# Starting a batch's chain of maxima three messages earlier in a graph attention kernel

### Which function is being tuned?

```python
h_all = jnp.einsum('nf,rof->rno', x, W).reshape(r, n, h, d)
h_src, h_dst = h_all[edge_type, src], h_all[edge_type, dst]
scores = jnp.einsum('ehd,hd->eh', h_src, attn_src) + jnp.einsum('ehd,hd->eh', h_dst, attn_dst)
scores = jnp.where(scores > 0, scores, 0.2 * scores)
amax = jnp.maximum(segment_max(scores, dst), 0.0)
w = jnp.exp(scores - amax[dst])
w = w / (segment_sum(w, dst) + 1e-12)[dst]
out = segment_sum(h_src * w[..., None], dst)      # dst is sorted
x = layernorm(x + out)
```

### What was edited?

On all three engines the parts of the chain are placed three messages earlier. The matmuls of the logits go from message 4 to 1, the copy of the logits and the maxima likewise, carries from 5 to 2, slopes and crossing from 6 to 3, the shift and the exponential from 7 to 4, the turn of the weights from 8 to 5, and the rescaling factors from 9 to 6. No operation is added or removed, and the buffers are the same. The places of `inverse` and `statistics`, of the one-hot rows `dst_rows` and of `pick` stay.

```diff
 # TensorE
                     if b < NB:
-                        if i == 4:
+                        if i == 1:
                             logits(b)
+                        if i == 2:
+                            gather_ends(b)
+                        if i == 3:
+                            spread_open(b)
                         if i == 5:
-                            gather_ends(b)
-                        if i == 6:
-                            spread_open(b)
-                        if i == 8:
                             turn_weights(b)
                             spread_rise(b)
 # ScalarE
                     if b < NB:
+                        if i == 1:
+                            keep_logits(b)
                         if i == 4:
-                            keep_logits(b)
-                        if i == 7:
                             weights(b)
-                        if i == 8:
+                        if i == 5:
                             denominators(b)
-                        if i == 9:
+                        if i == 6:
                             rises(b)
 # VectorE
                     if b < NB:
-                        if i == 4:
+                        if i == 1:
                             maxima(b)
-                        if i == 5:
+                        if i == 2:
                             carries(b)
-                        if i == 6:
+                        if i == 3:
                             slopes(b)
                             crossing(b)
-                        if i == 7:
+                        if i == 4:
                             shifted(b)
```

### Where does the old version spend its time?

The page is one execution under the profiler, slowest core; times in us unless marked ns, Lnnn a source line. Parts: engine busy times, 40 slices in busy tenths (PEclk is TensorE's granted clock), DMA queues, the critical chain, the costliest instruction groups (busy, mean ns, idle before and its releaser), DMA issues.

```text
span 815.8 us, 12377 instructions
## 1 busy us (share of the span) xinstructions
PE 623.4 (76%) x2914; PEld 425.0 (52%) x2914; DVE 493.4 (60%) x1434; ACT 331.0 (41%) x950; POOL 452.4 (55%) x473
## 2 busy tenths in 40 slices
PE   4999999993367869776888688787878886876660
PEld 4788888882244535443554455544545544544330
DVE  4522311111466757984777677777757785876777
ACT  3444444443024334551544334445425453343412
POOL 0100000003777777777777777777777777778243
PEclk9999999996558888997999689997989989999685
DMA  8454574434656665666666666666666666653004
GB/s 287 148 221 185 193 271 179 172 160 137 180 147 175 179 185 140 186 182 165 187 178 155 169 173 190 178 154 173 182 177 178 170 166 172 176 143 93 2 0 157
DMA packets 79170, 135.90 MB, mean 167 GB/s; under 512 B 44931, under 2 KB 53672, under 8 KB 75875
## 3 DMA queue, kind: packets, MB, share of 16 engines
q0 software_dynamic: 21472, 60.63, 28.9%
q1 hardware_dynamic: 53860, 71.27, 26.8%
q10 hardware_dynamic: 3766, 3.20, 1.2%
HBM read 102.55 MB, written 32.51 MB: 166 GB/s over the span
## 4 chain that ended last, share of the span: by engine, by line
PE 51%; POOL 15%; DVE 10%; issue 9%; DMA 7%; ACT 5%; DVEq 1%; SPq 0%; POOLq 0%; ACTq 0%
PE psH L630 20%; PE psH L508 17%; POOL G L445 15%; DMA G<-table,idx 6%; PE psX L578 4%; ACT apart L710 3%; PE psE L589 3%; PE psE L498 2%; PE psE L593 2%; ACT onehot L718 2%; DVE G L1090 2%; DVE fwd L1029 1%; DVE st L1132 1%; DVE accW L1105 1%; DVEq L1093 1%
## 5 line engine op out<-in xcount | busy, mean ns | idle before, releaser
L445 POOL DMA_INDIRECT G<-table,idx x440 | 420.8, 956 | 295.0 <-DMA sdst_d<-sdo 161.2
L630 PE MATMUL psH<-G,onehot 128*128 128x264 f32 x880 | 286.0, 458 | 72.9 <-DVE G L1090 39.1
L630 PEld LDWEIGHTS psH<-G,onehot 128*128 128x128 f32 x880 | 173.6, 218 | 144.3 <-ACT onehot L718 71.3
L710 ACT ACTIVATE apart<-iota_f,negslot 128x128 f32<-128x128 f32 x440 | 151.8, 392 | 9.8 <-DMA sdst_d<-sdo 5.5
L1090 DVE TENSOR_TENSOR G<-G,psH 128x512 f32<-128x512 f32 x220 | 149.0, 677 | 0.5 <-issue 0.5
L508 PE MATMUL psH<-WTh,xT 128*128 128x512 f32 x400 | 137.1, 405 | 0.0
L1105 DVE TENSOR_TENSOR accW<-psH,accW 128x264 f32 x220 | 94.3, 429 | 32.3 <-PE psH L630 25.5
L578 PE MATMUL psX<-ohT,sdw 128*64 128x256 bf16 x660 | 77.5, 312 | 28.6 <-DMA sdw<-sdst_d 15.6
L718 ACT ACTIVATE onehot<-apart 128x256 f32<-128x256 f32 x220 | 88.9, 404 | 15.5 <-PE psH L630 15.2
L684 ACT COPY hbuf<-psH 128x512 f32<-128x512 f32 x100 | 58.6, 586 | 85.9 <-PE psH L508 85.9
L724 ACT COPY zc<-psE 80x256 f32<-80x256 f32 x22 | 8.1, 368 | 200.5 <-DVE fwd L1029 200.5
(11 more groups left out here) (150 smaller groups left out, 472.4 us busy)
## 6 DMA issues: line engine op xcount, KB each, us to landing
table<-hbuf SPq DMA_DIRECT2D x24, 1056.0 KB, 4.0
drow<-dst_d SPq DMA_DIRECT2D x22, 640.0 KB, 6.1
sdw<-sdst_d SPq DMA_DIRECT2D x220, 48.0 KB
typ<-typ_d SPq DMA_DIRECT2D x44, 160.0 KB, 6.0
G<-table,idx POOLq DMA_INDIRECT x440
msk<-mask_d SPq DMA_DIRECT2D x22, 160.0 KB
xres<-in_x ACTq DMA_DIRECT2D x6, 512.0 KB, 8.7
out<-xres SPq DMA_DIRECT2D x4, 640.0 KB
```

The costliest lines, as they stand in the source:

```text
L445: nc.gpsimd.indirect_dma_start(G[:, (b % SLOTS) * TILES + t * B + i, :], None, table, bass.IndirectOffsetOnAxis(ap=idx[:, b * B + i, t:t + ...
L630: mm = nc.tensor.matmul(psP[s % 2][:, 0:ROW], onehot[:, s % HOTS, t, :], G[:, (b % SLOTS) * TILES + t * B + i, :], start=t == 0, stop=t == ...
L710: a_ = nc.scalar.activation(apart[:, s % 2, t, :], iota_f[:, :], ACT.Abs, bias=negslot[:, s, t:t + 1])
```

### What were the times without the change?

| what | value |
|---|---|
| time, median of 3 | 820.44 us |
| profiled execution: its time, its span | 817.45 us, 815.8 us |
| PE busy | 623.4 us (76%) |
| DVE busy | 493.4 us (60%) |
| POOL busy | 452.4 us (55%) |
| ACT busy | 331.0 us (41%) |
| granted TensorE clock, mean | 0.883 |

### What was expected?

POOL's gathers bound the kernel, so only the end moves: 3.6 to 5.7 us more for three messages, less up to 4.0 and 0.5, net likeliest +1 on 820.44, giving 821.3 us, range 818.3 to 825.0.

### Faster or slower?

Change in run time: +0.54%.

The changed kernel takes 823.12 us (median of 14 runs, 819.17 to 825.36), the kernel before 818.52 us (14 runs, 816.64 to 820.53). The 820.44 us known ahead of the prediction were the median of three of these. The ratio is 1.0054 with a 95% interval of 1.0039 to 1.0070: slower by about 4.4 us (0.0054 x 818.52), between 3.2 and 5.7.

What follows compares the result with a forecast made beforehand.

Steps and rivals of the forecast that it cites:

- the likeliest case: Whole kernel: time within 0.3% of the kernel before, chance 0.60, with a likeliest net of +1 us.
- its net: Behind the last gather: added messages less time given back, -1 to +5 us, likeliest +1.
- The loop does not change: Up to the last gather: three slots keep POOL supplied either way, so this part should not move.
- Three more messages cost 3.6 to 5.7 us: Behind the last gather: three more steps, each 1.2 us at DVE's pace or 1.9 us at PE's.
- The lower bound: Three more messages at DVE's pace, 1.2 us each (product 0.68, merge 0.43): 3.6 us.
- mf and mx give back up to 4.0 us: Last batch's maxima: moved ahead of POOL's second pair, mf and mx mostly escape it, saving up to 4.0 us.
- the scan ml: Last batch's maxima: ml, 1.26 us against 0.72, gives back 0.5 us.
- GpSimd's first pair of operations "may touch the chain": Last batch's chain: POOL's first pair, released only after the last maxima, may touch the chain; no size given.
- its +5: Behind the last gather: the slow end of the net change, given as -1 to +5 us.
- The way to the faster side: Last stretch regains 4.5 us, PE's clock stays up, backlog passes at DVE's pace: near 817.5 us; faster 0.08.

Runs made afterwards that it cites:

- the other kernel with every batch early: The changed kernel with POOL's first pair of normalisation operations released one message earlier, ahead of the last maxima: 817.62 us, ratio 0.9994.
- the early and the late kernel: Early: the changed kernel with POOL's first pair released one message earlier, 817.62 us. Late: the kernel before with POOL's second pair released at message 8, 813.46 us.

### Why the prediction held its range and missed its likeliest case

The prediction was 821.3 us, 818.3 to 825.0, with no change over 0.3% as the likeliest case (0.60) and slower by more at 0.32. Measured were 823.12 us and a ratio of 1.0054 (1.0039 to 1.0070). The time lies in the range, slower was the right side, but the likeliest case did not come: the growth is 4.4 us, not 1. That the time came within 2 us is in part luck. The prediction counted from 820.44 us, the median of three runs; in 14 runs the kernel before takes 818.52 us. Counted from there its net gives 819.4 us, and its range would have ended at 823.1 us, at the measured time.

**The main cause.** The kernel runs at the rate of GpSimd's gathers to the last one (0.3 us between two, also in the changed kernel), and moving the chain moved three messages of the older batch from ahead of the last gather's landing to behind it: between the first scan of the last batch (fwd) and that batch's first rescaling VectorE starts ten products instead of seven. From fwd to the layer norm the trace shows 47.56 us instead of 43.88, 3.68 of the 4.4 us. With the last batch alone on the new places the kernel took 821.75 us, ratio 1.0047 (1.0031 to 1.0062), with the same 47.56 us. The three messages' price was not offset. The time that two VectorE operations of the chain, mf and mx, got back was lost again in two others, ohB and rise. All four took longer where they ran beside GpSimd's division of finished windows.

**The loop does not change: held.** The prediction read GpSimd, at 1.25 us a gather and never held up by TensorE, as the limit of the loop. With 21 of 22 batches on the new places the stretch from the first gather to the last was 553.99 us, against 553.68 before. The 555.37 us in the changed kernel's own profile did not recur in the other kernel with every batch early (553.11 us); what made them stays open. The kernel with 21 batches on the new places took 820.43 us all the same, ratio 1.0028 (1.0011 to 1.0045). By its trace a seam of its own making explains it: 13 messages between the last two chains, so that TensorE started the last logits late, and fwd came 6.95 us after the last gather's start instead of 4.63. That is read from one trace and was not tested.

**Three more messages cost 3.6 to 5.7 us: held for the changed kernel.** The window from the chain's end (dif) to the rescaling of the last batch grew from 7.53 to 11.68 us, 4.15 us for three messages, at a granted TensorE clock of 0.56 before and 0.72 after. The lower bound was set too high: it took 1.2 us a message at VectorE's pace, where the product of 0.68 us and the merge of 0.43 us sum to 1.11 and two products follow each other in 0.94 us (767.82 and 768.76). And the size is not fixed: with GpSimd's operations moved away from the chain in both, the early and the late kernel differ by 2.5 us in this window (10.18 against 7.66 us), at clocks of 0.97 and 0.54.

**mf and mx give back up to 4.0 us: held by itself.** These two last steps of the maxima fell from 2.24 and 2.76 us to 0.47 and 0.48, and the scan ml, priced at 0.5 us, from 1.26 to 0.69. That this time was on the path of the kernel before is shown too: with GpSimd's second pair of operations released behind them there, the kernel took 813.46 us, ratio 0.9947 (0.9925 to 0.9968).

**GpSimd's first pair of operations "may touch the chain": the step that failed.** The prediction named it and gave it no price: its priced terms come to between -0.9 and +1.2 us, and its +5 is not worked out. It cost as much as mf and mx gave back. The first pair used to run mostly while VectorE waited for the last gathers. In the changed kernel it is released only behind the last maxima, and it caught ohB, 1.83 us instead of 0.26, and rise, an operation on 8x1 elements, 2.64 us instead of 0.14: 4.07 us more. TensorE then sat idle for 3.55 us, until VectorE's next product. With this pair released one message earlier, and nothing else different from the changed kernel, the time was 817.62 us, ratio 0.9994 (0.9981 to 1.0008), and the stretch from fwd to the layer norm 43.39 us. Had the prediction priced this term by what the second pair had cost through mf and mx, about 4.0 us, its sum would have been 3.6 to 5.7, less 4.0 and 0.5, plus 4.0: about +3 to +5 us.

**The way to the faster side did not come.** It had the time given back and the older batch passing at VectorE's pace: near 817.5 us, some 3 us less than the 820.44 it counted from. In the changed kernel the granted clock was 0.72 from dif to the rescaling. Even with the first pair away from ohB and rise and a clock of 0.97 there, the kernel was only as fast as before.

The Trainium skill, page "SBUF — State Buffer", section "Who interferes with whom", says that a VectorE instruction with two SBUF inputs contends with a GpSimd instruction that reads SBUF, through a shared port pair that is "an exclusive lock", and that one with at most one SBUF input, outside the two-port modes, does not. This case's traces agree for these operations: rise, with two SBUF inputs, began at 762.13 us and ended at 764.77 us, with GpSimd's operation on xres (762.12 to 764.77 us), while fwd, which reads one input from PSUM, kept its 0.68 us beside that operation in the kernel with the first pair earlier.

### What carries over to other kernels?

Where a stream of gathers sets the rate, starting the consumer's chain earlier in program order may only move other work behind the last gather: count what each order leaves after the last landing. Here the 21 batches before the last showed no cost, and the last one alone 3.8 us. When work is moved near GpSimd's arithmetic, ask which VectorE operations meet it: here an operation of 0.14 us lost as much (2.50 us) as one of 0.48 (2.28 us). Place the release so that GpSimd runs while VectorE waits. An experiment that changes places in the last turn only should be read with its seam: it alters the distance between two turns as well.

### What was not expected of the hardware?

An operation on 8x1 elements took 2.64 us instead of 0.14, and one of 8x128 took 1.83 instead of 0.26, beside GpSimd's operations of 128x1280 elements. The 8x20 product LR, between them, kept 0.16 us: its start, 762.04 us, lies in the gap between GpSimd's two operations (762.04 to 762.12 us). VectorE's batch statistics, with one input, in SBUF, ran beside GpSimd at their usual pace: in the kernel before, five took 1.72 us from 778.49 us, beside GpSimd's operation from 778.61 to 781.26 us, and 1.68 us from 795.87 us, with GpSimd idle.

The moment of the first gather differed by 2.7 us (195.21 to 197.89 us) among six profiles of programs that are the same up to there; a difference of that size between two single profiles need not come from a change.
